# A Perceiver block on one core: in the cross-attention loop the projection of the values is issued ahead of that of the keys, and ScalarE copies both key halves behind both pairs of exponentials

## The chip, the core and the metric

The kernel runs on one core of one Trainium2 chip. The metric is the device time of one execution in microseconds (us), the median of the runs shown. Lower is better.

## What is computed

Three residual blocks follow one another on `x` of 64 batches x 32 rows x 256: a cross attention to a context of 257 rows a batch, a grouped self attention over the 32 rows, and a mixture of experts. Only the first is touched here. Cut to it, the reference reads:

```python
q = _qdq(x) @ _qdq(wq).T + bq            # x is layer-normed; 64 batches, 32 rows, 256 wide
kv = cond @ wkv.T + bkv                  # cond is ctx_2048: 64 x 257 x 256
k, v = jnp.split(kv, 2, axis=-1)
# 16 heads of 16
attn = jax.nn.softmax(jnp.einsum('bnhd,bmhd->bhnm', q, k) * scale, axis=-1)
o = jnp.einsum('bhnm,bmhd->bnhd', attn, v).reshape(B, N, C)
out = _qdq(o) @ _qdq(wp).T + bp          # _qdq: round to 8-bit steps of each row's largest value
x = x + out
```

## The kernel before, in words

The program is written engine by engine: every engine has a queue of its own, in the order of the Python code, and semaphores order the engines among each other. Three phases lie around the one of interest: `phase_queries` (norm, quantised query projection), `phase_cross` (this case), `phase_self`, and `phase_experts`.

`phase_cross` takes one batch a step, four batches a tile of 128 rows (BT = 4), 16 tiles. Tile 0 is written out, tiles 1 to 14 are a hardware loop (`Fori`), tile 15 is written out again; the function `rounds` calls an engine's `one(it, b, more, before)` for each. The work is staged over batches. In the step of batch n, TensorE (PE) does, in this order:

- `scores(n + 2)`, L867: the scores of batch n + 2 in two halves (c = 0, 1), each from one half of the keys; a half waits until ScalarE has copied its key half (`k_ready`) and until the exponentials of the batch before have been taken from the same PSUM banks (`exp_done`). Banks 0 to 3.
- `turn_probs(n + 1)`, L885: transposes of the probabilities into banks 4 and 5.
- `attend(n)`, L910: probabilities times values, into bank 7.
- `keys(n + 3)`, L846: 12 matmuls, six for each key half (o = 0, 1), into banks 4 and 5. These are the banks of the transposes, so the first half waits for VectorE's copy of the transposed probabilities (`pT_dve`), the second for ScalarE's (`pT_act`).
- `values(n + 3)`, L855: 12 matmuls into bank 6; they wait for VectorE's copy of the values before (`v_ready`).
- in the step b = 0 of a tile `turn_ints` (L892), in b = 1 `project` (L898), for the tile before: its quantised output is turned and projected. `turn_ints` waits for VectorE's `quantised` and for `o_stored`, that is for VectorE's output of this step's batch.

The context of a batch reaches keys and values as a pair of rounded parts: ScalarE writes the high part `ch` (`context_hi`, L651), GpSimd the remainder `cl` (`context_lo`, L603), each with two buffers. A buffer is free again when the batch two before has been projected; ScalarE's wait for that is on `v_mm`, which the values' last matmul raises.

The other engines' queues in the same step:

- ScalarE (ACT): `ints_out` in b = 1 (L672), `context_hi(n + 4)` (L651), `probs_out(n + 1)` (L668, its half of the transposed probabilities), `exps(n + 2)` half 0 (L662, two rows of exponentials), `keys_out(n + 3)` half 0 (L655), `exps(n + 2)` half 1, `keys_out(n + 3)` half 1.
- VectorE (DVE): `values(n + 2)` (L717, the copy `v`), `maxima(n + 2)` half 0 (L723, `nmax`), `probs_out(n + 1)` (L730, `pT`), `maxima(n + 2)` half 1, `output(n)` (L776, L779, L784, `otile`). In b = 0 `quantise` is strewn in between for the tile before: L739, L741, L743, then the rounding L745 and the clip L120 ahead of `output`. In b = 2 come `add_projected` (L756) ahead of the copy of the values and `tile_stats` (L762 to L770).
- GpSimd (POOL): in b = 0 the bias L624 first, in b = 1 `self_w.split` (L230, L233: a slice of the self attention's weights split in two parts), then in each step `last_key(n + 1)` (L617, behind all exponentials of n + 1), `mask_queries(n + 3)` (L609), `context_lo(n + 4)` (L603). GpSimd's step is issued about when ScalarE's and PE's next one begins, as it waits for what they produce.
- SyncE (SP): the loads of the context and of the values' last rows, behind `ctx_split` and `last_ready`.

The order that the change touches stands in three places: `one` of ScalarE (L673 to L690), `values` of PE (L850), `one` of PE (L916 to L932).

Of the kernel before, what the change touches and what calls it, by code (L numbers as in the profile page):

```python
# [506 lines left out]
def phase_cross(nc, t, X, wpT_h, wpT_l, mv, ps, qT, ident, vlast_dram, first, self_w):  # L507
# [10 lines left out]
    with ctx:  # L518
# [24 lines left out]
        ctx_hi, ctx_split = sem("ctx_hi"), sem("ctx_split")  # L543
# [15 lines left out]
        def rounds(eng, one):  # L559


            for b in range(BT):
                one(0, b, AHEAD, None)
            with eng.Fori(0, NT - 2) as before:
                for b in range(BT):
                    one(before + 1, b, AHEAD, before)
            for b in range(BT):
                one(NT - 1, b, min(AHEAD, BT - 1 - b), NT - 2)

        @block.sync  # L570
        def _(sp):
            def last_values(batch, b):
                for h in range(4):
                    rows = vlast_dram[batch].rearrange("a (r s d) -> (a r) s d", r=RB, s=4)[:, h, :].partition_broadcast(NQ)
                    sp.dma_start(vl[h * NQ:(h + 1) * NQ, b, :, 0:XD], rows).then_inc(vl_loaded[b], 16)

            for b in range(BT):
                last_values(slice(b, b + 1), b)
            self_w.load(sp, sraw, slice(0, self_w.CHUNK))
            with sp.Fori(0, NT - 1) as it:  # L580
                for b in range(BT):

                    sp.wait_ge(ctx_split, it * BT + b + 1)
                    sp.dma_start(craw[:, b], t["ctxT"][bass.ds(it * BT + BT + b, 1)].rearrange("a (c p) k -> p (a c) k", p=P)) \
                        .then_inc(ctx_loaded[b], 16)
                    sp.wait_ge(last_ready, it * BT + b + 1)
                    last_values(bass.ds(it * BT + BT + b, 1), b)
                sp.wait_ge(self_w.split_done, it + 1)
                self_w.load(sp, sraw, bass.ds(it * self_w.CHUNK + self_w.CHUNK, self_w.CHUNK))
# [53 lines left out]
        @block.scalar  # L643
        def _(act):
            act.wait_ge(first.b_loaded, 48)

            def context_hi(n, u, slot, loads, reused):
                act.wait_ge(ctx_loaded[slot], loads * 16)
                if reused:
                    act.wait_ge(v_mm, n - 1)  # L650
                act.activation(ch[:, u, :, 0:NK], craw[:, slot], ACT.Copy).then_inc(ctx_hi, 1)  # L651

            def keys_out(n, u, c):
                act.wait_ge(k_mm, n * DC + c + 1)
                act.activation(k[:, u, c, :], ps[:, 4 + c, 0:NK], ACT.Identity, bias=bk[:, c:c + 1]).then_inc(k_ready, 1)  # L655

            def exps(n, u, half, reused):
                act.wait_ge(nmax_ready, n * 2 + half + 1)
                if reused:
                    act.wait_ge(last_ready, n - 1)  # L660
                for r in (2 * half, 2 * half + 1):
                    act.activation(probs[:, u, r, 0:NK], ps[:, r, 0:NK], ACT.Exp, bias=nmax[:, u, r:r + 1]).then_inc(exp_done, 1)  # L662

            def probs_out(n, u, reused):
                act.wait_ge(p_turned, n * 2 + 2)
                if reused:
                    act.wait_ge(o_mm, n - 1)
                act.activation(pT[:, u, 1, :], ps[:, 5, :], ACT.Copy).then_inc(pT_act, 1)  # L668

            def ints_out(tile):  # L670
                act.wait_ge(ints_turned, tile + 1)
                act.activation(intsT[:, :, :], ps[:, 7, D:2 * D].rearrange("p (c n) -> p c n", c=DC), ACT.Identity, bias=shift[:, :]) \  # L672
                    .then_inc(ints_copied, 1)  # L673

            def one(it, b, more, before):
                n, u = it * BT + b, b % 2
                if b == 1 and before is not None:
                    ints_out(before)
                if more >= 4:
                    context_hi(n + 4, u, b, it + 2, True)  # L680
                if more >= 1:
                    probs_out(n + 1, 1 - u, not (isinstance(it, int) and n == 0))
                if more >= 2:
                    exps(n + 2, u, 0, True)
                if more >= 3:
                    keys_out(n + 3, 1 - u, 0)
                if more >= 2:
                    exps(n + 2, u, 1, True)
                if more >= 3:
                    keys_out(n + 3, 1 - u, 1)  # L690

            context_hi(0, 0, 0, 1, False)
            context_hi(1, 1, 1, 1, False)
            for c in range(DC):
                keys_out(0, 0, c)
            exps(0, 0, 0, False)
            exps(0, 0, 1, False)
            context_hi(2, 0, 2, 1, True)
            for c in range(DC):
                keys_out(1, 1, c)  # L700
            context_hi(3, 1, 3, 1, True)
            probs_out(0, 0, False)
            exps(1, 1, 0, False)
            keys_out(2, 0, 0)
            exps(1, 1, 1, False)
            keys_out(2, 0, 1)
            act.wait_ge(shift_ready, 1)
            rounds(act, one)
            ints_out(NT - 1)

# [122 lines left out]
        def _(pe):  # L833
# [4 lines left out]
            def keys(n, u, turned, split):  # L838
                pe.wait_ge(ctx_split, n + 1)
                for o in range(DC):  # L840
                    if turned:
                        pe.wait_ge((pT_dve, pT_act)[o], n - 1)
                    elif split:
                        pe.wait_ge(k_ready, (n - 1) * DC + o + 1)
                    for m, (c, (i, j)) in enumerate((c, x) for c in range(DC) for x in THREE):
                        last = nc.tensor.matmul(ps[:, 4 + o, 0:KP], w2[i][:, c, o * P:(o + 1) * P], c2[j][:, u, c, :],  # L846
                                                start=m == 0, stop=m == 3 * DC - 1)
                    last.then_inc(k_mm, 1)

            def values(n, u, reused):  # L850
                if reused:
                    pe.wait_ge(v_ready, n)
                for kb in range(2):
                    for m, (c, (i, j)) in enumerate((c, x) for c in range(DC) for x in THREE):
                        last = nc.tensor.matmul(ps[:, 6, kb * D:(kb + 1) * D], c2[i][:, u, c, kb * P:(kb + 1) * P],  # L855
                                                w2[j][:, c, D:2 * D], start=m == 0, stop=m == 3 * DC - 1)
                last.then_inc(v_mm, 1)

            def scores(n, u, reused):
                pe.wait_ge(q_masked, n + 1)  # L860
                for c in range(DC):
                    pe.wait_ge(k_ready, n * DC + c + 1)
                    if reused:
                        pe.wait_ge(exp_done, (n - 1) * RB + 2 * c + 2)
                    for g in range(4):
                        dims, rows = slice(g * NQ, (g + 1) * NQ), slice(g % 2 * ROWS, g % 2 * ROWS + ROWS)
                        last = nc.tensor.matmul(ps[rows, 2 * c + g // 2, 0:NK], q[dims, u, c].rearrange("p h n -> p (h n)"),  # L867
                                                k[dims, u, c, :], start=True, stop=True)
                        if g % 2:
                            last.then_inc(s_mm, 1)  # L870
# [43 lines left out]
            def one(it, b, more, before):  # L914
                n, u = it * BT + b, b % 2
                if more >= 2:  # L916
                    scores(n + 2, u, True)
                if more >= 1:
                    turn_probs(n + 1, 1 - u, more >= 2, False, True)
                if b == 1 and before is not None:  # L920

                    pe.wait_ge(ints_copied, before + 1)
                if b == 2 and before is not None:
                    pe.wait_ge(y_added, before + 1)
                attend(n, u, b)
                if more >= 3:
                    keys(n + 3, 1 - u, True, True)
                    values(n + 3, 1 - u, True)
                if b <= 1 and before is not None:

                    pe.wait_ge(o_stored, n + 1 + CREDIT)
                    (turn_ints, project)[b](before)  # L932
# [925 lines left out]
```

## Time and profile before

| | us |
|---|---|
| median of 3 runs | 1155.31 |
| lowest, highest | 1155.24, 1156.42 |
| the profiled execution, its own time | 1158.19 |
| its span in the trace | 1156.5 |
| TensorE busy in the span | 1012.6 (88%) |
| VectorE, ScalarE, GpSimd busy | 662.9, 494.6, 389.8 |
| DMA engines, mean rate | 74 GB/s |

The profiled execution is 2.9 us above the median; 1.7 us of its time lie outside its span. A row of the timeline gives a start from the span's beginning, a length, the engine, the line, the operation with what it writes and reads, and in brackets how long the engine was idle before it and what ended that. Rows that follow each other on one engine overlap a little, as the engines are pipelined. PEld is TensorE's loading of weights, beside its matmuls.

### The profile page before, as it was taken

What the parts mean: (1) busy time and instruction counts of PE and PEld (TensorE: products, weight loads), DVE (VectorE), ACT (ScalarE), POOL (GpSimd) and SP (SyncE); (2) the same over time, 40 slices, a digit from 0 to 9 for tenths busy, and PEclk for the clock granted to TensorE, in tenths of its full rate; (3) what the DMA queues carried; (4) which work ended last, traced back from release to release, by engine and by line L of the source; (5) the groups of instructions that cost most, each with busy time, mean ns of one, the idle gap of its engine ahead of it and who ended that gap; (6) DMA issues with size and microseconds to landing.
All of it is one profiled execution on the core that took longest, in us unless ns stands there. A gap on an engine that the chain in (4) does not pass through costs nothing. (4 is left out here: it accounts for less than half of the span.)

```text
span 1156.5 us, 32264 instructions
## 1 busy us (share of the span) xinstructions
PE 1012.6 (88%) x11844; PEld 826.0 (71%) x11844; DVE 662.9 (57%) x1913; ACT 494.6 (43%) x1050; POOL 389.8 (34%) x474
## 2 busy tenths in 40 slices
PE   3699999999999995799999999866879999999970
PEld 2588778777787784678888888766846666666650
DVE  5557777777777776454544554646933333333326
ACT  4566566556565654333332333321124444444430
POOL 1144443344443440421010000000047767677630
PEclk9899999999999996899999999875579999999995
DMA  5032222222222211100000000049223333333329
GB/s 175 6 68 59 55 53 57 65 56 51 57 58 64 50 37 49 40 1 1 1 2 1 0 0 1 1 147 425 93 67 101 103 98 102 96 104 100 100 68 351
DMA packets 84147, 85.71 MB, mean 74 GB/s; under 512 B 44784, under 2 KB 74928, under 8 KB 83440
## 3 DMA queue, kind: packets, MB, share of 16 engines
q1 hardware_dynamic: 74128, 57.74, 16.7%
q0 software_dynamic: 9120, 26.47, 7.7%
q8 instruction: 44, 0.72, 0.3%
q10 hardware_dynamic: 832, 0.59, 0.2%
q14 instruction: 23, 0.19, 0.1%
HBM read 67.79 MB, written 16.97 MB: 73 GB/s over the span
## 5 line engine op out<-in xcount | busy, mean ns | idle before, releaser
L1769 PE MATMUL ps<-wgu,xT_e 128*128 x380 | 160.0, 544 | 0.3 <-issue 0.3
L1730 DVE COPY aT<-ps 128x256 f32<-128x256 f32 x95 | 40.3, 424 | 163.2 <-PE ps L1778 163.2
L1671 POOL DMA_INDIRECT xg<-token_rows,from_row x95 | 92.2, 970 | 107.5 <-POOLq L1365 77.3
L1676 POOL DMA_INDIRECT pair_rows<-y,to_row x95 | 93.7, 986 | 60.1 <-ACT y L1704 58.0
L662 ACT ACTIVATE probs<-ps,nmax 128x257 f32<-128x257 f32 x256 | 106.6, 473 | 3.0 <-DVE nmax L723 3.0
L1769 PEld LDWEIGHTS ps<-wgu,xT_e 128*128 128x128 f32 x380 | 72.4, 191 | 41.2 <-issue 36.4
L846 PE MATMUL ps<-ch,wkv_h 128*128 128x258 f32 x256 | 77.9, 304 | 25.5 <-DVE pT L730 21.2
L603 POOL TENSOR_TENSOR cl<-craw,ch 128x514 fp32r<-128x514 f32 x64 | 76.2, 1190 | 70.6 <-ACT ch L651 70.5
L1787 PE MATMUL ps<-wd,aT 128*128 x380 | 97.8, 380 | 0.4 <-ACT y L1704 0.4
L723 DVE TENSOR_REDUCE nmax<-ps 128x2 f32<-128x514 f32 x128 | 87.4, 684 | 6.6 <-PE ps L867 6.6
L1278 PE MATMUL ps<-sWo_hi,o_h 128*128 128x256 f32 x256 | 75.7, 296 | 3.9 <-DVE o_l L1147 3.9
L655 ACT ACTIVATE k<-ps,bk 128x257 f32<-128x257 f32 x128 | 61.5, 481 | 41.3 <-PE ps L846 41.3
L1697 ACT ACTIVATE silu<-ps 128x224 f32<-128x224 f32 x95 | 33.9, 357 | 98.8 <-PE ps L1769 98.8
L1278 PE MATMUL ps<-sWo_lo,o_h 128*128 128x256 f32 x256 | 74.2, 290 | 0.0
L1278 PE MATMUL ps<-sWo_hi,o_l 128*128 128x256 f32 x256 | 74.1, 290 | 0.0
L717 DVE TENSOR_TENSOR v<-ps,bv_bc 128x512 f32<-128x512 f32 x64 | 44.1, 689 | 51.1 <-PE ps L855 50.6
L846 PE MATMUL ps<-cl,wkv_h 128*128 128x258 f32 x256 | 73.0, 285 | 0.0
L846 PE MATMUL ps<-ch,wkv_l 128*128 128x258 f32 x256 | 72.9, 285 | 0.0
L855 PE MATMUL ps<-wkv_h,ch 128*128 128x256 f32 x256 | 72.6, 284 | 0.0
L855 PE MATMUL ps<-wkv_h,cl 128*128 128x256 f32 x256 | 72.6, 283 | 0.0
L855 PE MATMUL ps<-wkv_l,ch 128*128 128x256 f32 x256 | 72.4, 283 | 0.0
L617 POOL TENSOR_TENSOR last_part<-vl,probs 128x68 f32<-128x68 f32 x64 | 19.4, 304 | 153.8 <-ACT probs L662 151.9
(265 smaller groups left out, 2572.5 us busy)
## 6 DMA issues: line engine op xcount, KB each, us to landing
craw<-in_ctxT SPq DMA_DIRECT2D x64, 257.0 KB, 2.8
wgu<-in_eGU SPq DMA_DIRECT2D x4, 2560.0 KB, 17.0
wgu<-pair_rows SPq DMA_DIRECT2D x4, 2048.0 KB, 14.8
wd<-in_eWd SPq DMA_DIRECT2D x1, 6144.0 KB, 34.0
vl<-vlast_scratch SPq DMA_DIRECT2D x256, 8.0 KB, 1.6
sraw<-in_sWqkv SPq DMA_DIRECT2D x16, 192.0 KB, 2.5
resid<-in_x SPq DMA_DIRECT2D x4, 512.0 KB, 9.8
self_wraw<-in_sWo SPq DMA_DIRECT2D x2, 1024.0 KB, 8.9
```

What stands on the lines that cost most here:

```text
L603: nc.gpsimd.tensor_tensor(cl[:, u, :, 0:NK], craw[:, slot], f32(ch[:, u, :, 0:NK]), ALU.subtract).then_inc(ctx_split, 1)
L655: act.activation(k[:, u, c, :], ps[:, 4 + c, 0:NK], ACT.Identity, bias=bk[:, c:c + 1]).then_inc(k_ready, 1)
L662: act.activation(probs[:, u, r, 0:NK], ps[:, r, 0:NK], ACT.Exp, bias=nmax[:, u, r:r + 1]).then_inc(exp_done, 1)
L717: nc.vector.tensor_tensor(v[:, slot, :, :, 0:XD], ps[:, 6, :].rearrange("p (k h d) -> p k h d", k=2, h=XH), bv_b[:, :].rearrange("p (h d) ...
L723: nc.vector.tensor_reduce(nmax[:, u, 2 * half:2 * half + 2], ps[:, 2 * half:2 * half + 2, 0:NK], AX, ALU.max, negate=True).then_inc(nmax_r ...
L846: last = nc.tensor.matmul(ps[:, 4 + o, 0:KP], w2[i][:, c, o * P:(o + 1) * P], c2[j][:, u, c, :], start=m == 0, stop=m == 3 * DC - 1)
L855: last = nc.tensor.matmul(ps[:, 6, kb * D:(kb + 1) * D], c2[i][:, u, c, kb * P:(kb + 1) * P], w2[j][:, c, D:2 * D], start=m == 0, stop=m = ...
L1278: last = nc.tensor.matmul(ps[:, 6 + j // 2, j % 2 * D:(j % 2 + 1) * D], o2[a][:, h, j * P:(j + 1) * P], W["o"][b][:, kv * SG + h, :], star ...
L1671: nc.gpsimd.indirect_dma_start(out=xg[b][:, :], out_offset=None, in_=rows, in_offset=bass.IndirectOffsetOnAxis(ap=from_row[:, i:i + 1], ax ...
L1676: nc.gpsimd.indirect_dma_start(out=pairs, out_offset=bass.IndirectOffsetOnAxis(ap=to_row[:, i:i + 1], axis=0), in_=y[i % NY][:, :], in_off ...
L1769: last = nc.tensor.matmul(ps[:, i % 2, 0:2 * UW], xT[:, i % NW, c * P:(c + 1) * P], wgu[:, bass.ds(at + c * 2 * CW, 2 * UW)], start=c == 0 ...
L1787: last = nc.tensor.matmul(ps[:, 6 + i % 2, 0:D], aT[:, i % 2, c * P:(c + 1) * P], wd[:, bass.ds(at + c * D, D)], start=c == 0, stop=c == 1)
```

## The change

PE issues the values' projection ahead of the keys' in each step of `rounds`, and `values` gets a wait of its own for the context's split; the code ahead of `rounds` (batches 0 to 2) keeps keys first. ScalarE issues the first key half's copy behind the second pair of exponentials instead of between the pairs.

```diff
@@ -682,11 +682,10 @@
                     probs_out(n + 1, 1 - u, not (isinstance(it, int) and n == 0))
                 if more >= 2:
                     exps(n + 2, u, 0, True)
-                if more >= 3:
-                    keys_out(n + 3, 1 - u, 0)
                 if more >= 2:
                     exps(n + 2, u, 1, True)
                 if more >= 3:
+                    keys_out(n + 3, 1 - u, 0)
                     keys_out(n + 3, 1 - u, 1)
@@ -848,6 +847,7 @@
             def values(n, u, reused):
+                pe.wait_ge(ctx_split, n + 1)
                 if reused:
                     pe.wait_ge(v_ready, n)
@@ -924,8 +924,8 @@
                 attend(n, u, b)
                 if more >= 3:
+                    values(n + 3, 1 - u, True)
                     keys(n + 3, 1 - u, True, True)
-                    values(n + 3, 1 - u, True)
```

PE's queue before, at the end of step b = 2 and the start of b = 3 in the hardware loop (the five rows after each row with a wait, and eleven after the values' first, are left out as they repeat the pattern; `ps` is PSUM, `wkv_h` and `wkv_l` the parts of the weights):

```order
L910 MATMUL ps<-v,pT 32x17 x31
L839 REGISTER_ALU
L846 MATMUL ps<-ch,wkv_h 128x258 [waits pT_dve,ctx_split]
...
L846 MATMUL ps<-ch,wkv_h 128x258 [waits pT_act]
...
L855 MATMUL ps<-wkv_h,ch 128x256 [waits v_ready]
...
L862 ISA [waits q_masked_r]
L864 ISA [waits k_ready]
L867 MATMUL ps<-k,q_masked 64x257 [waits exp_done]
L867 MATMUL ps<-k,q_masked 64x257 x3
L862 REGISTER_ALU
L864 REGISTER_ALU [waits k_ready]
```

The same place in the changed kernel (from L683 to L850 the lines of the code are one lower):

```order
L910 MATMUL ps<-v,pT 32x17 x31
L850 REGISTER_ALU
L855 MATMUL ps<-wkv_h,ch 128x256 [waits v_ready,ctx_split]
...
L845 MATMUL ps<-ch,wkv_h 128x258 [waits pT_dve,ctx_split]
...
L845 MATMUL ps<-ch,wkv_h 128x258 [waits pT_act]
...
L862 ISA [waits q_masked_r]
L864 ISA [waits k_ready]
L867 MATMUL ps<-k,q_masked 64x257 [waits exp_done]
L867 MATMUL ps<-k,q_masked 64x257 x3
L862 REGISTER_ALU
L864 REGISTER_ALU [waits k_ready]
```

The values' twelve matmuls moved between attend and the keys' first wait, and nothing but the row of a wait is left between the keys' last matmul and the scores' first.

ScalarE's queue in the hardware loop, step b = 0, as a difference:

```order
 L662 ACTIVATE probs<-ps,nmax 128x257 [waits last_ready,nmax_ready]
 L662 ACTIVATE probs<-ps,nmax 128x257
+L658 REGISTER_ALU
+L662 ACTIVATE probs<-ps,nmax 128x257 [waits last_ready,nmax_ready]
+L662 ACTIVATE probs<-ps,nmax 128x257
 L654 ISA
 L655 ACTIVATE k<-ps,bk 128x257 [waits k_mm]
-L658 REGISTER_ALU
-L662 ACTIVATE probs<-ps,nmax 128x257 [waits last_ready,nmax_ready]
-L662 ACTIVATE probs<-ps,nmax 128x257
 L654 REGISTER_ALU
 L655 ACTIVATE k<-ps,bk 128x257 [waits k_mm]
```

The first key half's copy moved behind the second pair of exponentials; the second half's copy was there already. The queues of VectorE, GpSimd and SyncE hold the same instructions in the same order as before.

## Rows read from the trace of the kernel before

**Rows 1.** Busy time in the loop: span, engines (instructions), granted clock, DMA share, GB/s

```profile
68.00:440.00 372.00, 349.45 (x7517) 297.25 (x7516) 276.72 (x759) 222.53 (x509) 154.91 (x230) 1.00 0.25 55
```

**Rows 2.** Waits, 60 to 450 us: who waited for whom, us in total, times, longest

```profile
PE ps L846 <- DVE pT L730: 21.2, 61, 0.8
```

**Rows 3.** Timeline, PE, step b = 3: start, us, engine, line, operation

```profile
304.80 1.10 PE L867 MATMUL ps<-k,q_masked 32*64 32x257 f32 x16
305.28 0.61 PE L867 MATMUL ps<-k,q_masked 32*64 32x257 f32 x8
306.47 0.74 PE L910 MATMUL ps<-v,pT 128*32 128x17 f32 x64
307.41 0.36 PE L846 MATMUL ps<-ch,wkv_h 128*128 128x258 f32 x1 [0.20 <-DVE pT L730]
...
308.09 0.28 PE L846 MATMUL ps<-ch,wkv_l 128*128 128x258 f32 x1
...
310.22 0.28 PE L855 MATMUL ps<-wkv_h,cl 128*128 128x256 f32 x1
310.43 1.10 PE L867 MATMUL ps<-k,q_masked 32*64 32x257 f32 x16
```

**Rows 4.** Timeline, DVE, ACT and POOL in that step and after it

```profile
306.58 0.69 DVE L730 COPY pT<-ps 128x512 f32<-128x512 f32 x1 [0.33 <-PE ps L885]
...
308.41 0.48 ACT L655 ACTIVATE k<-ps,bk 128x257 f32<-128x257 f32 x1 [0.47 <-PE ps L846]
...
308.79 0.83 ACT L662 ACTIVATE probs<-ps,nmax 128x257 f32<-128x257 f32 x2
...
309.50 0.48 ACT L655 ACTIVATE k<-ps,bk 128x257 f32<-128x257 f32 x1
...
310.54 0.63 ACT L651 ACTIVATE ch<-craw 128x514 fp32r<-128x514 f32 x1 [0.55 <-PE ps L855]
...
311.25 1.19 POOL L603 TENSOR_TENSOR cl<-craw,ch 128x514 fp32r<-128x514 f32 x1 [0.83 <-ACT ch L651]
```

**Rows 5.** Timeline, step b = 1, PE

```profile
318.29 0.74 PE L910 MATMUL ps<-v,pT 128*32 128x17 f32 x64
...
319.23 0.36 PE L846 MATMUL ps<-ch,wkv_h 128*128 128x258 f32 x1 [0.20 <-DVE pT L730]
...
322.15 0.28 PE L898 MATMUL ps<-wpT_h,intsT_o 128*128 128x256 f32 x1
```

**Rows 6.** Timeline, step b = 2, PE and DVE; the last row opens the next step

```profile
322.72 1.10 PE L867 MATMUL ps<-k,q_masked 32*64 32x257 f32 x16
...
324.39 0.74 PE L910 MATMUL ps<-v,pT 128*32 128x17 f32 x64
...
325.73 0.68 DVE L723 TENSOR_REDUCE nmax<-ps 128x2 f32<-128x514 f32 x1
...
325.96 0.35 PE L846 MATMUL ps<-ch,wkv_h 128*128 128x258 f32 x1 [0.83 <-DVE pT L730]
...
329.00 0.66 PE L867 MATMUL ps<-k,q_masked 32*64 32x257 f32 x8
```

**Rows 7.** Timeline, step b = 0, DVE, POOL and PE

```profile
312.39 0.83 POOL L230 TENSOR_TENSOR sWqkv_hi<-sraw,ones_cross 128x384 f32 x1
...
313.39 1.02 POOL L233 TENSOR_TENSOR sWqkv_lo<-sraw,sWqkv_hi 128x384 f32 x1 [0.17 <-POOL sWqkv_hi L230]
313.41 1.14 DVE L745 TENSOR_SCALAR rounded_o<-otile,rs_o 128x256 f32<-128x256 f32 x1
...
314.59 0.29 DVE L120 TENSOR_SCALAR ints_o<-rounded_o 128x256 f32<-128x256 f32 x1
...
315.27 0.92 DVE L784 TENSOR_TENSOR otile<-ps,rinv 32x64 f32<-32x64 f32 x4
...
316.25 0.44 PE L892 MATMUL ps<-ident,ints_o 128*128 128x128 f32 x2
...
316.61 1.10 PE L867 MATMUL ps<-k,q_masked 32*64 32x257 f32 x16
```

**Rows 8.** All instructions of L745: ns min/median/max, first and last start

```profile
L745 DVE TENSOR_SCALAR rounded_o<-otile,rs_o x16: 347/1141/1143, 95.3 to 449.7; 128x256 f32<-128x256 f32 x16
```

## The prediction

> **What bounds the kernel now.** I read first the busy time in stretches, then the waits, then the timeline of one tile of four steps. In the loop PE is busy 349 of 372 us at a granted clock of 1.00, which is the level of 2.4 GHz; the DMA engines stand at a quarter [rows 1]. So PE is the bound, and its gaps are what can be won. The waits name one gap above all: the keys' first matmul waits for VectorE's copy `pT`, 61 times, 21.2 us together, up to 0.8 us [rows 2]. The timeline shows where. One tile takes 329.00 - 304.80 = 24.20 us: step b = 3 takes 310.43 - 304.80 = 5.63, b = 0 takes 6.18, b = 1 takes 6.11, b = 2 takes 6.28 [rows 3, 5 to 7]. In b = 0 another gap stands at the end: `turn_ints` starts at 316.25, and VectorE's `otile` ended at 315.27 + 0.92 = 316.19. That step is bound by VectorE, not by PE [rows 7].
>
> **What the change removes: PE's wait ahead of the keys.** Where nothing holds PE, the next group starts about 0.07 us before the modelled end of the one before (310.22 + 0.28 against 310.43) [rows 3]. Attend spans 0.74, so its follower could start 0.67 behind attend's start. Today the keys start 0.94 behind in b = 3 and in b = 1, and 325.96 - 324.39 = 1.57 behind in b = 2 [rows 3, 5, 6]: gaps of 0.27, 0.27 and 0.90. The first matmul after a gap takes 0.36 where others take 0.28, so I add 0.08 for the restart. With the values in front, what they need is old: the copy `v` is made at the start of the step, and the context's remainder `cl` for them ended at 311.25 + 1.19 = 312.44 [rows 4], 6.5 us ahead of attend's end in the next step. So the new wait on `ctx_split` costs nothing. The copies `pT` then have the values' 1.42 us (12 matmuls at (310.22 - 308.09) / 18 = 0.118 us each [rows 3]) in which to end, more than the largest gap. Removed: 0.35, 0.35 and 0.98 in b = 3, 1 and 2.
>
> **What it adds: the key copies come onto PE's path.** Today the values' 1.42 us hide ScalarE's two copies `k`; behind the change the scores follow the keys at once. Let L be the start of the keys' last matmul. A copy starts 308.41 - 308.09 = 0.32 behind the last matmul of its half and takes 0.48 [rows 3, 4], so the second ends at L + 0.80. PE answers an engine's end in 0.06 (316.19 to 316.25) to 0.14 us (`pT` ends at 307.27, the keys start at 307.41) [rows 3, 4, 7], so the second key half is there at L + 0.86 to 0.94. The scores would start at L + 0.21, and their second half 305.28 - 304.80 = 0.48 later, at L + 0.69 [rows 3]. The stall is 0.17 to 0.25, up to 0.33 with a restart; I take 0.25. The first half comes 0.71 earlier (six matmuls), at L + 0.15 to 0.23, and is just in time. The stall strikes only where keys meet scores directly: the scores of b = 3 and of b = 0. Ahead of b = 1 stands `turn_ints`, ahead of b = 2 `project` (322.15 to 322.72, 0.57 [rows 5, 6]), which covers it. I book the stall to the step whose scores are split.
>
> Is ScalarE free in time? In b = 3 it idles 0.47 us before the first copy [rows 4]. That idle time starts at 307.94, 3.14 behind the scores; there the second exponentials can now start, and the first key copy two pitches (0.71) behind, at 3.85. PE offers that half at 1.67 + 0.67 + 1.42 + 0.59 + 0.32 = 4.67 (attend's start, attend, values, five pitches, the copy's delay). Spare: 0.8. In b = 2 VectorE's `nmax` for the second pair ends at 326.41, 3.69 behind the scores [rows 6]; the copy can start at 3.74 + 0.71 = 4.45. Spare: 0.22. So moving the copy behind the exponentials costs nothing in any step.
>
> **What it moves: b = 0.** ScalarE's `ch` starts today 0.32 behind the values' last matmul. It will stand behind the second key copy, which starts then; one pitch (308.79 - 308.41 = 0.38) later it can start. GpSimd follows: `cl`, then in its queue the split of the weights, L230 and L233. All three shift by 0.38 against the scores' start: L233 from 2.96 to 3.34, its end from 3.98 to 4.36. This matters, because VectorE's rounding L745 takes 1.14 us beside L233 and ends 0.14 behind it [rows 7], while the fastest of the 16 takes 0.35 [rows 8]. If the rounding keeps ending 0.14 behind L233, VectorE's `otile` and with it `turn_ints` come 0.38 later. The stall of 0.25 puts the rounding at 2.98 + 0.25 = 3.23 behind the scores' start. It may then start ahead of L233 (3.34) and end at 3.58; L233 would run to 4.60, and the clip, which meets it, end at 4.74 where it ends at 314.88 - 310.43 = 4.45 today: 0.29 later. Between 0.38 and 0.29 I take 0.33. PE itself would be done at 1.67 + 0.25 + 0.67 + 2.83 = 5.42, `turn_ints` starts today at 5.82: PE's removed gap and the stall both vanish in this wait. So b = 0 gets longer by 0.33, with the stall in it.
>
> The Trainium skill (SBUF — State Buffer, section "Who interferes with whom") says that VectorE and GpSimd share one pair of ports, that it goes whole to the one that starts first, and that the other waits for that instruction's end. By it the 0.29 would be the value of b = 0, and the sum 0.6 us lower. Today's rows agree with it: 1.14 us against 0.35.
>
> **The sum.** A tile changes by -0.35 (b = 1), -0.98 (b = 2), -0.35 + 0.25 (b = 3) and +0.33 (b = 0) = -1.10; 14 tiles of the hardware loop give -15.4. Tile 0 has no quantising and goes as b = 3: its first step has no stall, -0.35, three steps -0.10 each; tile 15 has one such step: -0.75 together. In all -16.2 us: span 1156.5 to 1140.3, the profiled execution 1158.19 to 1142.0. That execution lies 2.9 above the median; I carry the difference over: 1155.31 - 16.2 = **1139.1 us**. Other phases, SyncE's queue and the loads are untouched: a context is loaded four steps ahead.
>
> Bounds: least won, with the bare idle times of the trace (0.20, 0.83) for the gaps, no restart counted as removed, and a stall of 0.33: -0.20 - 0.83 + 0.13 + 0.38 = -0.52 a tile, 1155.31 - 7.3 = 1148. Most: stall 0.17, b = 0 at 0.17: -0.35 - 0.98 - 0.18 + 0.17 = -1.34, 1155.31 - 18.8 - 0.9 = 1135.6.
>
> **Rivals.**
> - *VectorE gets clear of L233 in b = 0.* By the rule above, who starts first decides, and 3.23 against 3.34 is close. If rounding and clip both pass before L233 gets the ports, PE is the bound of b = 0: 5.42 + 0.36 = 5.78 instead of 6.18. That is -0.40 instead of +0.33, 14 x 0.73 = 10.2 us less: 1129. For it: the order of the two turns round. Against: L233 waits at the door when the rounding ends, and the clip comes after. 12%.
> - *The lateness of b = 2 comes back.* VectorE is late there with `pT` and `nmax`; the wait could move from the keys to the exponentials, the key copies and the scores. Spare is 0.22, so it takes 1.2 us more than today's rows show to eat all 0.98: 1139.1 + 13.7 = 1152.8. 5%.
> - *Slower: ScalarE holds the ring.* Scores, `nmax`, both exponentials, both key copies, the next scores become one chain, as the first copy can no longer pass the second exponentials. If ScalarE's part takes x longer than booked, b = 2 loses x - 0.22 and b = 3 x - 0.8, and b = 0 and 1 are covered. The gain of 1.10 is gone at x = 1.06; at x = 1.4 a tile is 0.68 longer: 14 x 0.68 = 9.5, 1165 us. For it: the loop waits for `k_ready` in rows of their own between the matmuls, whose cost no row shows. Against: ScalarE idles 0.47 and 0.55 us a step [rows 4]. 7%.
> - *Nothing moves*, as gap and stall cancel: 1155. The queues show that the order does change, and b = 2 has 0.98 against 0.25. 2%.
>
> **The numbers.** The forecast has 74%. A measurement of this kernel can tell about 0.2% (2.3 us) from no change. Faster: 74 + 12 = 86%; within 0.2%: 5 + 2 = 7%; slower: 7%. The range takes in the first rival and the forecast up to nearly its least won: 1128 to 1147.
>
> **What would show it.** In the changed trace: no row in which the keys wait for `pT`, the values 0.67 behind attend; the keys' last matmul to the scores' second half about 0.95, with `k` as the releaser, in b = 3 and b = 0 only; steps of 5.5 (b = 3), 6.5 (b = 0), 5.8 (b = 1), 5.3 us (b = 2); `ch` directly behind the second `k`. I am wrong if b = 2 stays above 6, if scores wait in every step by more than 0.4, or if L745 in b = 0 takes 0.35 and `turn_ints` no longer waits for `otile`.

## The result, and the profile after

| | before | after |
|---|---|---|
| median, us | 1155.87 (4 runs, 1155.24 to 1157.48) | 1147.34 (4 runs, 1145.26 to 1149.4) |
| ratio | | 0.9924, 95% interval 0.9902 to 0.9946 |
| profiled execution, its span | 1158.19, 1156.5 | 1149.4, 1147.7 |

The change wins 8.5 us (by the ratio 6.2 to 11.3), about half of the 16.2 that I forecast, and the time lies just above the range. In the loop's steady steps the change does what was forecast, by amounts that differ in two terms; what the sum had no term for stands in the loop's first pass.

The loop, by the busy time in a stretch (columns as in [rows 1]):

```profile
68.00:430.00 362.00, 354.18 (x7444) 293.38 (x7442) 276.74 (x757) 227.84 (x503) 156.63 (x230) 1.00 0.25 57
```

PE is idle 7.8 us where it was idle 22.5 [rows 1]. The waits of the loop (60 to 450 us) hold no row any more in which the keys wait for `pT` [rows 2: 21.2 us, 61 times]. The main ones left in the hardware loop are `turn_ints`' wait for `otile` and one that no engine ends (`issue`):

```profile
PE ps L892 <- DVE otile L783: 3.3, 14, 0.3
PE ps L855 <- issue: 3.3, 3, 2.0
```

A steady step b = 2 on PE and ScalarE in the timeline:

```profile
296.59 0.74 PE L910 MATMUL ps<-v,pT 128*32 128x17 f32 x64
297.30 0.36 PE L855 MATMUL ps<-wkv_h,ch 128*128 128x256 f32 x1
297.50 0.28 PE L855 MATMUL ps<-wkv_l,ch 128*128 128x256 f32 x1
...
298.82 0.28 PE L845 MATMUL ps<-ch,wkv_h 128*128 128x258 f32 x1
...
299.74 0.48 ACT L655 ACTIVATE k<-ps,bk 128x257 f32<-128x257 f32 x1 [0.25 <-PE ps L845]
300.13 0.28 PE L845 MATMUL ps<-ch,wkv_l 128*128 128x258 f32 x1
300.34 1.37 PE L867 MATMUL ps<-k,q_masked 32*64 32x257 f32 x16
300.45 0.47 ACT L655 ACTIVATE k<-ps,bk 128x257 f32<-128x257 f32 x1 [0.24 <-PE ps L845]
300.82 0.62 ACT L651 ACTIVATE ch<-craw 128x514 fp32r<-128x514 f32 x1
```

Three things are to be seen. The values follow attend with no gap (they start at 297.30, 0.71 behind attend's start, where the keys started 1.57 behind it in [rows 6]). The next scores, those of b = 3, take 1.37 instead of 1.10: their second half comes 0.27 late, behind the key copy that ends at 300.92. And ScalarE's `ch` stands directly behind that copy. But the values' first matmul takes 0.36 and the second comes 0.20 behind it, though PE waited for nothing.

The step b = 0:

```profile
306.03 1.36 PE L867 MATMUL ps<-k,q_masked 32*64 32x257 f32 x16
...
309.28 0.35 DVE L744 TENSOR_SCALAR rounded_o<-otile,rs_o 128x256 f32<-128x256 f32 x1
309.36 1.13 POOL L233 TENSOR_TENSOR sWqkv_lo<-sraw,sWqkv_hi 128x384 f32 x1 [0.17 <-POOL sWqkv_hi L230]
309.66 0.98 DVE L120 TENSOR_SCALAR ints_o<-rounded_o 128x256 f32<-128x256 f32 x1
311.04 0.91 DVE L783 TENSOR_TENSOR otile<-ps,rinv 32x64 f32<-32x64 f32 x4
...
312.01 0.44 PE L892 MATMUL ps<-ident,ints_o 128*128 128x128 f32 x2 [0.24 <-DVE otile L783]
```

The rounding starts 3.25 behind the scores (forecast 3.23), 0.08 ahead of L233, and takes 0.35; the clip then takes 0.98, where it took 0.29 [rows 7]. `turn_ints` still waits for `otile` and starts 5.98 behind the scores, 0.16 later than before.

The steady steps, from scores to scores:

| us | b = 3 | b = 0 | b = 1 | b = 2 | tile |
|---|---|---|---|---|---|
| before | 5.65 | 6.19 | 6.12 | 6.28 | 24.2 |
| forecast | 5.5 | 6.5 | 5.8 | 5.3 | 23.1 |
| after | 5.70 | 6.35 | 5.87 | 5.41 | 23.3 |

The loop's first pass, tile 1, is another matter. Its steps take 6.36, 6.72, 9.04 and 6.64 from b = 0 to b = 3, 5.4 us more than the steady ones. PE's three gaps there, and the stretch around the second of them, the last column but two being the granted clock:

```profile
100.72 0.28 PE L855 MATMUL ps<-wkv_h,ch 128*128 128x256 f32 x1 [0.68 <-issue]
...
108.61 0.28 PE L855 MATMUL ps<-wkv_h,cl 128*128 128x256 f32 x1 [1.96 <-issue]
...
117.11 0.38 PE L855 MATMUL ps<-wkv_h,ch 128*128 128x256 f32 x1 [0.67 <-issue]
```

```profile
106.00:108.00 2.00, 0.65 (x26) 0.53 (x15) 1.93 (x9) 1.41 (x5) 0.00 (x0) 1.00 0.52 133
108.00:110.00 2.00, 1.39 (x9) 1.39 (x9) 0.85 (x4) 0.38 (x2) 0.72 (x2) 0.79 0.03 6
110.00:112.00 2.00, 2.00 (x11) 2.00 (x11) 0.69 (x1) 0.15 (x1) 0.00 (x0) 0.50 0.16 15
```

PE stands still inside a group of matmuls whose inputs are all there. Behind the longest gap, in which PE stood still for 1.96 us, the granted clock is 0.79 on average from 108 to 110 and 0.50 from 110 to 112: 0.50 is the level of 1.2 GHz. The DMA queues have a row for the loading of instructions (packets, MB, share):

```profile
q8 instruction: 44, 0.72, 0.3%
```

That is 0.72 MB / 44 = 16 KB a packet. In the first pass one starts at 98.5, one at 106.3 and one at 114.4, and PE resumes 2.2, 2.4 and 2.7 us behind each. Before the change there were packets at 97.1, 104.8 and 111.8, and no gap. Counted from PE's first instruction in the trace, weight loads and waits with it, PE resumes at number 1985, 2241 and 2498, which are 256 and 257 apart; in e1 and e2 below it stops at the same numbers.

So the account of the profiled execution is: the span is 1156.5 - 1147.7 = 8.8 us shorter. From the first scores to the last it is 369.7 us instead of 377.7, 8.0 less; with the 5.4 of the first pass the pace is worth 13.4. The first scores also start 1.0 us earlier (58.8, before 59.8), at a place that the change does not touch; in the traces below that start lies anywhere from 58.5 to 60.5.

### The profile page after: what moved, and what is told of

Same layout as the page of the kernel before. It is cut to its first block and busy times, and to the rows that moved or that the text cites. A ratio compares the mean times of both kernels' runs of the same rounds, so it can differ in the third digit from the quotient of the medians.

```text
span 1147.7 us, 32327 instructions
## 1 busy us (share of the span) xinstructions
PE 1019.0 (89%) x11844; PEld 823.6 (72%) x11844; DVE 663.9 (58%) x1913; ACT 502.0 (44%) x1050; POOL 391.6 (34%) x474
## 5 line engine op out<-in xcount | busy, mean ns | idle before, releaser
L855 PE MATMUL ps<-wkv_h,ch 128*128 128x256 f32 x256 | 77.4, 302 | 1.3 <-issue 1.3
L867 PE MATMUL ps<-k,q_masked 32*64 32x257 f32 x1024 | 77.4, 394 | 1.2
L845 PE MATMUL ps<-ch,wkv_h 128*128 128x258 f32 x256 | 73.6, 288 | 4.3 <-POOL cl L603 4.3
L1787 PEld LDWEIGHTS ps<-wd,aT 128*128 128x128 f32 x380 | 64.8, 190 | 5.8 <-issue 0.9
```

The lines of the kernel that those rows point to most:

```text
L1787: last = nc.tensor.matmul(ps[:, 6 + i % 2, 0:D], aT[:, i % 2, c * P:(c + 1) * P], wd[:, bass.ds(at + c * D, D)], start=c == 0, stop=c == 1)
```

## The experiments

All results, with the steady steps of those in which they differ:

| kernel | median, us | before, us | ratio, 95% | b = 3, 0, 1, 2 |
|---|---|---|---|---|
| e1_again | 1148.68 | 1157.32 | 0.9924, 0.9910 to 0.9937 | 5.70 6.35 5.87 5.41 |
| e2_pe_only | 1160.09 | 1157.32 | 1.0028, 1.0019 to 1.0037 | 6.07 6.73 5.88 5.60 |
| e3_act_only | 1156.36 | 1157.32 | 0.9990, 0.9981 to 0.9999 | 5.63 6.18 6.12 6.29 |
| e4_halves | 1140.89 | 1157.32 | 0.9856, 0.9839 to 0.9873 | 5.41 6.19 5.89 5.57 |
| e5_one_wait | 1143.99 | 1156.85 | 0.9884, 0.9869 to 0.9899 | 5.69 6.34 5.87 5.40 |
| e6_before_wait | 1157.50 | 1156.85 | 1.0002, 0.9993 to 1.0011 | as before |
| e7_split_later | 1139.05 | 1156.85 | 0.9848, 0.9824 to 0.9871 | 5.69 5.88 5.92 5.41 |
| e8_halves_split | 1133.10 | 1156.85 | 0.9798, 0.9784 to 0.9811 | 5.41 5.66 5.89 5.56 |
| e9_combined | 1130.28 | 1156.61 | 0.9763, 0.9745 to 0.9781 | 5.41 5.62 5.87 5.50 |
| e10_wait_in_attend | 1143.29 | 1156.61 | 0.9887, 0.9873 to 0.9902 | as e5 |
| e11_before_two | 1156.70 | 1156.61 | 0.9995, 0.9984 to 1.0006 | as before |
| e12_before_split | 1149.59 | 1156.61 | 0.9935, 0.9922 to 0.9947 | 5.63 5.87 6.13 6.28 |
| e13_shift36 | 1146.32 | 1157.79 | 0.9907, 0.9891 to 0.9924 | as after |
| e14_one_wait_shift36 | 1145.96 | 1157.79 | 0.9896, 0.9873 to 0.9918 | as after |
| e15_shift72 | 1150.43 | 1157.79 | 0.9940, 0.9917 to 0.9962 | as after |
| e16_one_wait_shift72 | 1149.22 | 1157.79 | 0.9941, 0.9920 to 0.9963 | as after |

### The changed kernel once more, and each half of the change alone

> The changed kernel once more. Theory 'code': in the first pass of the hardware loop PE arrives earlier than before and runs out of fetched instructions; the three gaps that no engine ends (0.68, 1.96 and 0.67 us, between the values' matmuls of tile 1) and the drop of the granted clock behind the longest come again, in tile 1 and in no later one, and the time is again 8 to 10 us under the kernel before. Rival 'chance': they belong to that one execution; this trace has none of them, and the time is 12 to 13 us under the kernel before, as its steps say (14 tiles of 23.3 instead of 24.2 us).

The steps are the same to 0.02 us. The gaps of the first pass are there again, 0.95, 1.14 and 0.41 long and at the same matmuls, 2.5 together instead of 3.3; the clock stayed at 1.00, and the pass loses 3.1 us instead of 5.4. The first two:

```profile
101.10 0.28 PE L855 MATMUL ps<-wkv_h,ch 128*128 128x256 f32 x1 [0.95 <-issue]
...
108.14 0.28 PE L855 MATMUL ps<-wkv_h,cl 128*128 128x256 f32 x1 [1.14 <-issue]
```

The second kernel has PE's new order with ScalarE's old one (a difference against the changed kernel):

```diff
                     exps(n + 2, u, 0, True)
+                if more >= 3:
+                    keys_out(n + 3, 1 - u, 0)
                 if more >= 2:
                     exps(n + 2, u, 1, True)
                 if more >= 3:
-                    keys_out(n + 3, 1 - u, 0)
                     keys_out(n + 3, 1 - u, 1)
```

> PE issues values ahead of keys, ScalarE keeps the first key copy between the pairs of exponentials. Theory: ScalarE then waits for PE's first key half with the second exponentials behind it, so the second copy comes about 0.35 us later than in the changed kernel; the scores of b = 3 and b = 0 wait about 0.6 instead of 0.28 us, 0.7 us a tile, some 10 us over the changed kernel, near the kernel before. Rival: ScalarE's order is of no account, as it idles before the first copy in either; then the time is that of the changed kernel within 2 us.

It is slower than before. The timeline of a step b = 3 shows that the first key copy now waits long in front of the second exponentials, holds them up, and they stand in front of the second copy:

```profile
312.06 0.48 ACT L655 ACTIVATE k<-ps,bk 128x257 f32<-128x257 f32 x1 [1.65 <-PE ps L846]
312.43 0.83 ACT L662 ACTIVATE probs<-ps,nmax 128x257 f32<-128x257 f32 x2
312.68 0.66 PE L868 MATMUL ps<-k,q_masked 32*64 32x257 f32 x8
313.15 0.48 ACT L655 ACTIVATE k<-ps,bk 128x257 f32<-128x257 f32 x1
313.76 0.66 PE L868 MATMUL ps<-k,q_masked 32*64 32x257 f32 x8 [0.42 <-ACT k L655]
```

The scores' second half starts 1.08 behind the first where it needs 0.48. A tile takes 24.3 us, 0.96 more than in the changed kernel (0.7 were expected) and as long as before (24.2). That it comes out slower than before is the first pass: it loses 2.6 us in three gaps of the same kind.

```profile
101.78 0.28 PE L856 MATMUL ps<-wkv_h,ch 128*128 128x256 f32 x1 [0.42 <-issue]
...
109.03 0.28 PE L856 MATMUL ps<-wkv_h,cl 128*128 128x256 f32 x1 [1.14 <-issue]
...
116.17 0.39 PE L856 MATMUL ps<-wkv_h,ch 128*128 128x256 f32 x1 [0.41 <-issue]
```

The third kernel has ScalarE's new order with PE's old one.

> PE keeps keys ahead of values, ScalarE copies both key halves behind all exponentials. Theory: the values' 1.4 us hide the later copies, so the time is that of the kernel before within 0.2%. Rival: the earlier exponentials let GpSimd start earlier and shift L233 against the rounding in b = 0; then b = 0 changes by up to 0.5 us, 7 us in all.

Worth next to nothing by itself (0.1%): its steps are those of before. ScalarE's order pays only with the values in front; there it is worth 1160.09 - 1148.68 = 11.4 us. Neither part of the change wins more than 0.1% by itself.

### The stall of the scores

The values are cut in two: the half kb = 0 stands ahead of the keys and covers `pT`, the half kb = 1 behind them and covers the key copies.

```diff
-            def values(n, u, reused):
+            def values(n, u, reused, halves=(0, 1)):
...
-                for kb in range(2):
+                for kb in halves:
...
-                last.then_inc(v_mm, 1)
+                if 1 in halves:
+                    last.then_inc(v_mm, 1)
...
-                    values(n + 3, 1 - u, True)
+                    values(n + 3, 1 - u, True, (0,))
                     keys(n + 3, 1 - u, True, True)
+                    values(n + 3, 1 - u, True, (1,))
```

> The changed kernel with the values split: six matmuls ahead of the keys, six behind. Theory: 0.71 us ahead cover the copies pT but for some 0.15 us in b = 2, and 0.71 us behind cover the key copies, so the scores' stall of 0.28 us is gone in b = 3 and b = 0: tile steps about 5.4 (b = 3), 6.2 (b = 0), 5.9 (b = 1), 5.55 (b = 2), 23.0 us; about 4 us under the changed kernel. If the stall were not the key copies' but the cost of the scores' own waits in the loop, b = 3 would stay at 5.7 and the time would be that of the changed kernel or above.

The stall is gone. In a step b = 3 both key copies have ended (at 321.52) before the scores of b = 0 start, which take 1.10 again; b = 3 takes 5.41 instead of 5.70.

```profile
316.23 1.10 PE L868 MATMUL ps<-k,q_masked 32*64 32x257 f32 x16
...
321.04 0.48 ACT L655 ACTIVATE k<-ps,bk 128x257 f32<-128x257 f32 x1 [0.24 <-PE ps L845]
...
321.64 1.10 PE L868 MATMUL ps<-k,q_masked 32*64 32x257 f32 x16
```

b = 2 gives back 0.16, since six matmuls (0.71 us) no longer cover the whole lateness of `pT` there. Net 0.27 a tile, 14 x 0.27 = 3.8 us. The medians differ by 7.8. This kernel's first pass has shorter gaps (0.22 and 0.59) and loses 0.8 us where the changed kernel's loses 3.1 and 5.4; and its runs lie 9 us apart, the profiled one (1134.47) being the lowest, with 713.1 us behind the last scores where the changed kernel has 719.2.

### The ports in b = 0

GpSimd's split of the weights, L230 and L233, is issued one step later, where VectorE does not quantise. The edit is one line, made to the changed kernel, to e4 and to the kernel before:

```diff
-                if b == 1:
+                if b == 2:
                     self_w.split(pool, sraw, first.ones, it)
```

> The changed kernel with GpSimd's split of the self attention's weights (L230, L233) moved from b = 1 to b = 2 of its queue, so that it runs in PE's step b = 1, away from the rounding and the clip. Theory: rounding 0.35 and clip 0.29 us, VectorE's output is ready before PE's last keys, turn_ints waits for nothing and b = 0 takes 6.05 to 6.1 instead of 6.35 us; 14 x 0.27 = 4 us under the changed kernel. Rival: turn_ints is held by something else than these two (the o_stored of this step), b = 0 stays at 6.3 or more and the time does not move.

> The kernel before with nothing but GpSimd's weight split moved to b = 2. Theory: the rounding takes 0.35 instead of 1.14 us, VectorE's output no longer holds turn_ints, and b = 0 falls from 6.18 to PE's own 5.63 + 0.37 = 6.0 us: 14 x 0.18 = 2.5 us under the kernel before. Rival: the weight split meets another instruction of VectorE in its new place and gives the time back: 0 us.

> The split halves of the values (six matmuls ahead of the keys, six behind) with GpSimd's weight split moved to b = 2 as well. Theory: b = 0 there is also held by L233 beside the rounding (6.19 us); freed, it takes PE's own 5.4 + 0.37 = 5.8 us, 14 x 0.39 = 5.5 us under the halves alone, about 1135.5. Rival: VectorE's chain in b = 0 is too long even without the lock, and less than 2 us are won.

The step b = 0 of e7, which began at 346.75 (the last row opens the next step):

```profile
349.99 0.35 DVE L744 TENSOR_SCALAR rounded_o<-otile,rs_o 128x256 f32<-128x256 f32 x1
350.38 0.29 DVE L120 TENSOR_SCALAR ints_o<-rounded_o 128x256 f32<-128x256 f32 x1
351.06 0.91 DVE L783 TENSOR_TENSOR otile<-ps,rinv 32x64 f32<-32x64 f32 x4
...
352.32 0.38 PE L892 MATMUL ps<-ident,ints_o 128*128 128x128 f32 x2
352.63 0.66 PE L867 MATMUL ps<-k,q_masked 32*64 32x257 f32 x8
```

Rounding and clip take 0.35 and 0.29, and `turn_ints` no longer waits. b = 0 falls from 6.35 to 5.88, in the kernel before from 6.19 to 5.87, beside the halves from 6.19 to 5.66. So the meeting of the two engines is worth 0.32 to 0.53 a tile, 4.5 to 7.4 us. In all three I had booked less than the step gave: 0.27, 0.18 and 0.39, against 0.47, 0.32 and 0.53. The new place costs the changed kernel 0.05 in b = 1. In e12 the step's 0.32 is 4.5 of the 7.0 us; the rest no step of the loop shows. e7 still has gaps in its first pass (1.14 and 0.67, 2.6 us lost), e8 too (0.66 and 0.59, 1.2 lost); e12 has none.

### The gaps of the first pass

In the changed kernel the keys wait again for the context's split, although the values ahead of them have just done so. The first pair takes that wait out of the changed kernel, and puts the new one into the kernel before.

```diff
-            def keys(n, u, turned, split):
-                pe.wait_ge(ctx_split, n + 1)
+            def keys(n, u, turned, split, loaded=False):
+                if not loaded:
+                    pe.wait_ge(ctx_split, n + 1)
...
-                    keys(n + 3, 1 - u, True, True)
+                    keys(n + 3, 1 - u, True, True, True)
```

> The changed kernel without the keys' own wait on the context's split in the loop, which the values' wait ahead of it makes needless; PE's queue is as long as before the change (63 instructions fewer). Theory 'place': the three gaps in tile 1 hang on where the loop's instructions lie, which the additional wait shifted; they are gone or much shorter, and the time falls by 2 to 5 us against the changed kernel. Rival 'haste': they come from PE's arriving earlier; then they stay at 2.5 us together and the time stays at about 1148.7. The steps of the later tiles are the same in both (5.7, 6.35, 5.9, 5.4 us).

> The kernel before with nothing but the additional wait on the context's split in the values. Theory 'place': PE's queue is now as long as the changed kernel's, and gaps that no engine ends show in tile 1 between keys or values, 1 to 5 us in all; the time is 1 to 5 us over the kernel before. Rival 'haste': PE's pace is that of the kernel before, so there are no gaps, and the time is the kernel before's within 0.1%.

e5's steps are those of the changed kernel, and its tile 1 (6.36, 5.88, 5.43, 5.69) has no gap: 1144.0 us. PE arrives as early as in the changed kernel, so that alone does not make the gaps. e6 loses nothing that the runs can tell, and in its trace one step of tile 1 is 0.23 longer (6.35 for 6.12): in the old order the same wait costs nothing. The next pair adds a wait in attend, the first kernel to e5, the second to e6:

```diff
                 pe.wait_ge(pT_dve, n + 1)
+                pe.wait_ge(ctx_split, n + 1)
                 for r in range(RB):
```

> e5_one_wait (values first, one wait on the context's split) with a needless wait on it, fulfilled long ago, in attend: as many instructions on PE as in the changed kernel, at another place. Theory 'number': with the values first, it is the number of instructions in the loop's first pass that makes PE wait for them; the gaps come back (1 to 3.5 us in tile 1) and the time goes from 1144 to about 1148. Rival 'this wait': it is the second wait ahead of the keys alone; no gaps, the time stays at 1144.

> The kernel before with two needless waits a step, the one of e6_before_wait in the values and one in attend. Theory 'number': twice the added instructions; where one cost 0.23 us in step b = 1 of tile 1, two give gaps of 1 us and more in tile 1, and the time is 1 to 3 us over the kernel before. Rival: keys first is immune, tile 1 stays within 0.3 us and the time is the kernel before's.

No gaps in e10. e11 has none either, though two steps of its tile 1 take 0.2 longer (6.32 and 5.87), and its time is that of the kernel before. e10 is not quite what was expected of it: its PE has 1011 instructions a pass of the loop in the trace, e5's 1009 and the changed kernel's 1013. That their number is not the cause shows in e6, which has 1013 and no gap. Left were two theories: that a wait at this place makes the instruction block late, or that only the place of a block's boundary among the steps does. Four kernels shift the boundaries: ahead of the loop the values of batch 2 are projected 4 or 7 times instead of once, with the same result, that is 36 or 72 matmuls more.

```diff
-            def values(n, u, reused):
+            def values(n, u, reused, times=1):
...
-                for kb in range(2):
+                for kb in (0, 1) * times:
...
-            values(2, 0, True)
+            values(2, 0, True, 4)
             rounds(pe, one)
```

> The changed kernel; ahead of the rounds PE projects the values of batch 2 four times instead of once (the same results written again): 36 matmuls more, 36 x 0.118 = 4.2 us, once. Place theory (the three gaps of the loop's first pass come from where the boundary of an instruction block falls among the steps, so that it is asked for late): 36 matmuls shift every boundary against the steps. The gaps vanish or stand at other matmuls than the values' fourth, third and seventh, and the steps of tile 1 other than now. Wait theory (the second wait for the context's split ahead of the keys makes the sequencer late, wherever the boundary falls): three gaps of the same kind, at the values, 3 to 5 us together. Time: changed kernel plus 4.2, so 1151 to 1153 by the wait theory, 1147 to 1149 if the gaps vanish. Loop steps from tile 2 on unchanged: 6.35, 5.87, 5.41, 5.70.

> The kernel with one wait for the split (e5, 1144.0 us, no gaps), shifted by the same 36 matmuls: plus 4.2 us once. Wait theory: no gaps of the first pass, 1148. Place theory: e5 had no gaps because of where its boundaries fell, so they may come here: gaps of 0.4 to 2 us in tile 1, 1150 to 1153.

> As the first, with the values of batch 2 projected seven times: 72 matmuls more, 8.5 us once. Place theory: gaps somewhere else again, or none: 1151 to 1156. Wait theory: the same three gaps at the values, 1156 to 1158.

> One wait for the split, 72 matmuls more, 8.5 us once. Wait theory: no gaps, 1152.5. Place theory: gaps can come, 1154 to 1157.

With both waits in place and the code of the loop unchanged, e13 and e15 have no gap: tile 1 takes 6.35, 5.88, 5.40, 5.69 and 6.36, 5.89, 5.40, 5.70. In e13, from 66 to 428 us:

```profile
66.00:428.00 362.00, 357.46 (x7478) 297.20 (x7476) 276.50 (x758) 229.53 (x508) 156.81 (x230) 1.00 0.26 57
```

PE is idle 4.5 us instead of 7.8. The wait theory falls: it asked for three gaps and 1151 to 1153 us, and e13 took 1146.32. Less the 4.2 us of its added matmuls that is 1142.1; e15 less 8.5 gives 1141.9. The one-wait kernels stay without gaps too (1145.96 - 4.2 = 1141.7, 1149.22 - 8.5 = 1140.7). All four times lie 0.6 to 3.3 us below the lowest that was expected.

The packets and the count of instructions say more. In the changed kernel PE reaches the three instructions at which it stops 1.5, 0.4 and 2.0 us behind the start of a packet, and goes on 2.2, 2.4 and 2.7 behind it. In e13 it reaches the same numbers 4.4 to 4.6 us behind a packet, in e5 4.7 to 5.8, and does not stop. All traces together have 15 such gaps, in the changed kernel, e1, e2, e4, e7 and e8, each within two instructions of one of the three numbers. In 14 of them PE came 0.4 to 2.1 us behind the start of a packet, in one (0.22 long) 2.6; it went on 2.2 to 2.8 behind it. Where no gap is recorded, it came 2.3 us or more behind. So such a gap is a block that PE reaches before it is there, some 2.2 to 2.8 us after its packet's start.

What makes a packet start so late is not settled. e13 and e15, with the loop's code unchanged, show that it hangs on something that added matmuls ahead of the loop move: the place of the boundaries in the loop, or PE's time against the other engines, which the same matmuls move by 4.2 and 8.5 us. In e10 the three numbers fall on the values' sixth, fifth and ninth matmul instead of their fourth, third and seventh, so a shift by two matmuls goes with the loss of the gaps; that it is the cause there is argued, not shown. A packet's distance from the scores of its step does not decide: in the kernel before, two packets start 0.2 and 0.9 us behind scores, without a gap.

### Everything together

e8 with the needless waits of keys and of the values' second half left out:

```diff
-                pe.wait_ge(ctx_split, n + 1)
-                if reused:
-                    pe.wait_ge(v_ready, n)
+                if 0 in halves:
+                    pe.wait_ge(ctx_split, n + 1)
+                    if reused:
+                        pe.wait_ge(v_ready, n)
...
+                    values(n + 3, 1 - u, True, (0,))
+                    keys(n + 3, 1 - u, True, True, True)
+                    values(n + 3, 1 - u, True, (1,))
```

> Halves of the values around the keys, the weight split in b = 2 of GpSimd's queue, and the wait on the context's split only ahead of the values' first half (PE's queue as long as in the kernel before, less its second v_ready wait). Theory: the steps of the later tiles are as in e8_halves_split (5.4, 5.65, 5.9, 5.55 us) and the gaps of tile 1 (0.66 and 0.59 us) are gone: 1 to 3 us under e8_halves_split, about 1131. Rival: those short gaps stay, and the time is that of e8_halves_split within 0.5 us.

1130.3 us, 2.4% below before (the changed kernel is 0.8% below) and the fastest of all. In the loop PE has no idle time left to speak of, 343.91 of 344 us:

```profile
66.00:410.00 344.00, 343.91 (x7434) 297.27 (x7435) 264.79 (x758) 231.84 (x507) 154.48 (x232) 1.00 0.27 60
```

## Why the prediction was half right

**What bounds the kernel: right.** PE at a clock of 1.00 with gaps; the gaps that were removed came back as time, until e9 has next to none.

**The removed wait: right in kind, 0.36 a tile too large.** The keys no longer wait for `pT`. But 0.35, 0.35 and 0.98 were counted as removed, of which 0.08 each was a restart that I took to go with the gap. It does not: behind attend the first matmul takes 0.36 with or without a wait (297.30 above), and the values start 0.71 behind attend's start, not 0.67. 0.12 of each of the three stays; won are 0.23, 0.23 and 0.86. This is the mis-sized term: 14 x 0.36 = 5.0 us.

**The key copies: right.** Forecast 0.25 of stall in the scores of b = 3 and b = 0 alone; measured 0.27 (1.37 against 1.10), with the copy as what ends it (e4 removes it by covering the copies). ScalarE was free in time in every step, and e2 shows what its old order would have cost, 0.96 a tile.

**b = 0: right in mechanism, 0.16 too dear.** The rounding did turn ahead of L233. Measured is +0.17 against the 0.33 that I took. The Trainium skill (SBUF — State Buffer, section "Who interferes with whom") says that, where a VectorE instruction uses both of its port pairs, the pair shared with GpSimd belongs whole to the engine that starts first, and that the other waits for its end. VectorE's rows agree: the rounding takes 0.35 ahead of L233 and the clip 0.98 behind its start, against 1.14 and 0.29 [rows 7], and e7 has 0.35 and 0.29 with no split beside them. L233's own row agrees in part: it takes 1.13 where it took 1.02 [rows 7], 0.11 more, though the rounding runs on for 0.27 behind its start. That is where my 4.60 was off: L233 ended 4.46 behind the scores, and the clip, blocked from 309.66, ended 0.15 behind it (310.64 against 310.49), at 4.61 and not 4.74. The averaging of 0.38 and 0.29 had no ground once the order was seen to turn. 14 x 0.16 = 2.2 us in my favour.

**The loop's first pass: a term that was missing.** The sum books all 14 passes of the loop alike, at the pace of the steady steps, and gives the new wait and the other order of PE's code no cost of their own. As a wait the new one costs nothing (e6, e11). But in the first pass PE stood still three times for a block of code whose packet had started 0.4 to 2.0 us before: 5.4 us are lost in the profiled execution, 3.1 in e1. The gaps are absent with the keys' wait left out (e5) or moved (e10), and also with both waits in place behind added matmuls (e13, e15). The trace of before had the packets and no gap beside any, so I looked at none of them and gave the term no bound. Without it the time would have been in the range; this is the step that failed.

**The sum.** The steady steps give -0.91 a tile instead of -1.10, 14 x 0.91 = 12.7; with tile 0 and the ends of the loop the pace is worth 13.4 us (16.2 - 5.0 + 2.2), which is what the profiled execution shows between its first and last scores (8.0 + 5.4; in e1 10.7 + 3.1 = 13.8). That alone would have been 1142, within the range. The gaps take 3 to 5 of it: the medians say 8.5 and 8.6. The kernels without gaps and without added matmuls, e5 and e10, win 12.9 and 13.3, as the steps say. e13 to e16 win 15.7 to 17.1 less their added matmuls, 2 to 4 us more than their steps show; from first to last scores e13 wins the same 13.4, so the rest lies outside the loop and is not explained. There the times scatter: from the last scores to the end of the span it is 719.2 us in the changed kernel, 718.3 in e1, 717.5 in e13 and 713.1 in e4, with the same code.

**The rivals.** "VectorE gets clear of L233" did not happen, as the clip came after; e7 shows what it would have given, b = 0 at 5.88 where I gave 5.78. Neither the lateness of b = 2 nor a held ScalarE appeared.

**What stays open.** Why the packet of a block starts when it does. The runs show that PE stops where it reaches a block too soon behind its packet, and that added matmuls or a moved wait can change this; what sets the packet's time was not tried. Open too are the 2 to 4 us that e13 to e16 win outside the loop.

## What to carry to other kernels

A wait that goes must be replaced by work, and the work that covered something else must not all move: cut in two, it covers both (e4). Two engines that hold each other up should be kept apart in time before either one's order is tuned (e7, e12: one line for 4.5 us or more). And when a change adds or moves instructions in or ahead of a hardware loop, look at the loop's first pass by itself, between its steady steps and its loading of instructions.

## What the runs showed of the hardware that was not expected

The loading of code can stop a busy TensorE. In 15 gaps of six kernels PE resumed 2.2 to 2.8 us behind the start of a 16 KB packet on the instruction queue, in the first pass of the loop alone. Between 116 and 396 us, in the loop's later passes, the changed kernel has one such packet, where its first pass has three in four steps. The Trainium skill (Runtime: NRT & Kernel Launch, section "Instruction fetch mechanics") says that blocks of 16 KiB are fetched ahead in order and that the cost of crossing a boundary is mostly hidden. The size agrees (0.72 MB / 44). Hidden it is in e13 and in the kernel before, and not in the changed kernel, where it shows as gaps of 0.41 to 1.96 us; the measurement decides.

A gap costs more than its length: three gaps of 2.5 us together cost 3.1 in e1, where the clock stayed at 1.00, and three of 3.3 together cost 5.4 in the profiled execution, where it fell to 0.50 behind one of 1.96.

The first full-size matmul behind attend's 64 small ones takes 0.36 instead of 0.28, and the next comes 0.20 behind it instead of 0.12, whether PE waited in between ([rows 3], 307.41) or not (297.30 and 297.50 above).
